# Last attention layer: two batches per output projection, and its context normalised during the second layer

**Profiler page.** The page is one execution under the profiler, slowest core; times in us unless marked ns, Lnnn a source line. Parts: engine busy times, 40 slices in busy tenths (PEclk is TensorE's granted clock), DMA queues, the critical chain, the costliest instruction groups (busy, mean ns, idle before and its releaser), DMA issues.

```text
span 2102.1 us, 33446 instructions
## 1 busy us (share of the span) xinstructions
PE 1744.2 (83%) x11420; PEld 974.9 (46%) x11420; DVE 1440.9 (69%) x2550; ACT 1037.6 (49%) x1531; POOL 521.7 (25%) x269
## 2 busy tenths in 40 slices
PE   6999999699999794667767677775767999999997
PEld 3666566466666441334333333343333444444443
DVE  3666665265656434999999999996236787777752
ACT  3565566266666432555555555554234554444530
POOL 3000040000000001677666676675010000000000
PEclk9999999599999795888888878887687999999996
DMA  3101140000000003110110110100000000000000
GB/s 98 45 31 44 44 108 31 15 16 16 29 15 0 1 0 82 30 35 2 34 35 0 35 33 2 35 20 1 0 0 24 14 8 15 15 15 15 0 1 5
DMA packets 18620, 49.85 MB, mean 24 GB/s; under 512 B 3317, under 2 KB 10534, under 8 KB 18520
## 3 DMA queue, kind: packets, MB, share of 16 engines
q1 hardware_dynamic: 15496, 41.21, 6.0%
q0 software_dynamic: 3024, 7.40, 1.3%
HBM read 42.24 MB, written 6.37 MB: 23 GB/s over the span
## 4 chain that ended last, share of the span: by engine, by line
PE 62%; DVE 14%; issue 14%; ACT 4%; DMA 2%; POOL 2%; DVEq 1%; SPq 1%; ACTq 0%; POOLq 0%
PE PS L865 8%; PE TR L742 8%; PE PS L726 6%; DVE m L2076 4%; PE PS L1040 4%; PE PO L760 4%; PE PM L893 4%; PE PO L893 4%; PE PS L897 3%; PE PS L694 3%; PE PS L1257 2%; DVE VV L2080 2%; PE PS L689 2%; PE PM L1245 2%; DMA CT<-ctx_transposed 2%
## 5 line engine op out<-in xcount | busy, mean ns | idle before, releaser
L1040 PE MATMUL PS<-KTT,QP 128*128 128x500 f32 x336 | 242.5, 881 | 136.0 <-ACT ST L1563 118.1
L605 POOL TENSOR_SCALAR ST<-ST,limit 128x1500 f32<-128x1500 f32 x56 | 227.8, 4068 | 216.6 <-DVE limit L2140 216.6
L742 PE MATMUL TR<-ident,ST 112*125 112x112 f32 x1536 | 222.6, 281 | 1.5 <-issue 0.8
L742 PEld LDWEIGHTS TR<-ident,ST 112*125 112x125 f32 x1536 | 194.2, 191 | 61.0 <-issue 59.1
L1387 ACT ACTIVATE ST<-TR 125x448 f32<-125x448 f32 x256 | 138.8, 543 | 153.3 <-PE TR L742 153.3
L1040 PEld LDWEIGHTS PS<-KTT,QP 128*128 128x128 f32 x336 | 88.7, 279 | 258.0 <-issue 150.0
L2076 DVE MAX8 m<-VV 128x8 f32<-128x750 f32 x224 | 202.8, 926 | 0.0
L1378 ACT ACTIVATE ST<-ST,least_r 112x1500 f32<-112x1500 f32 x128 | 196.7, 1537 | 6.8 <-DVE least_r L1780 6.7
L609 POOL TENSOR_TENSOR ST<-ST 128x1500 f32<-128x1500 f32 x56 | 188.8, 3371 | 15.7 <-POOL ST L605 15.7
L1472 ACT ACTIVATE ST<-PS 125x448 f32<-125x448 f32 (+1 forms) x208 | 112.8, 544 | 155.6 <-PE PS L865 155.6
L865 PE MATMUL PS<-QP,KTT 128*125 128x448 f32 (+1 forms) x416 | 178.8, 567 | 4.0 <-ACT ST L1472 3.4
(11 more groups left out here) (331 smaller groups left out, 3028.2 us busy)
## 6 DMA issues: line engine op xcount, KB each, us to landing
NAT<-in_ctx SPq DMA_DIRECT2D x20, 750.0 KB
CT<-ctx_transposed SPq DMA_DIRECT2D x12, 750.0 KB, 10.5
ctx_transposed<-CT SPq DMA_DIRECT2D x8, 750.0 KB, 3.3
big<-in_L_ffn_W POOLq DMA_DIRECT2D x2, 2048.0 KB, 12.7
ST<-in_ctx SPq DMA_DIRECT2D x4, 750.0 KB
ST<-ctx_transposed SPq DMA_DIRECT2D x4, 750.0 KB, 4.4
big<-in_L_ffn_We POOLq DMA_DIRECT2D x2, 1024.0 KB, 13.5
ST<-in_L_xattn_Wkv SPq DMA_DIRECT2D x8, 128.0 KB, 2.6
```

Of the source, the lines that this page charges most:

```text
L605: pool.tensor_scalar(P[:, k % 2, :], SC[:, k % 2, :], limit[:, k % 2:k % 2 + 1], None, ALU.is_ge).then_inc(S("reached"), 1)
L742: mm = pe.transpose(TR[0:CK, (k + r) % 2, m * PAIR:(m + 1) * PAIR], RP[0:PAIR, k % RING, c * CK:(c + 1) * CK], ident[0:PAIR, 0:PAIR])
L1040: mm = pe.matmul(PS[:, n, 0:500], QP[:, par, 128 * j:128 * j + 128], KTT[:, par, n * 500:(n + 1) * 500], start=True, stop=True)
```

**Old kernel.**

| what | us |
|---|---|
| median of 3 executions | 2099.99 (2095.11 to 2100.63) |
| the profiled execution, its own time | 2103.91 |
| its span in the trace | 2102.1 |
| TensorE matmuls busy | 1744.2 (83%) |
| VectorE busy | 1440.9 (69%) |
| ScalarE busy | 1037.6 (49%) |
| GpSimd busy | 521.7 (25%) |
| last attention, 1692.6 to 1750.4: TensorE / VectorE / ScalarE / GpSimd busy | 57.80 / 43.54 / 27.88 / 2.97 |

**Task.**

```python
def _L3_xattn_ref(x, latents, ln1_w, ln1_b, ln2_w, ln2_b, Wq, Wkv, Wo):  # x: ctx_1024 (8, 1500, 128)
    xn = _layernorm(x, ln1_w, ln1_b)          # (x - mean) * rsqrt(var + eps) * w + b
    latn = _layernorm(latents, ln2_w, ln2_b)
    q = latn @ Wq
    kv_input = jnp.concatenate([xn, latn], axis=1)
    k, v = jnp.split(kv_input @ Wkv, 2, axis=-1)
    ...                                        # 16 heads of 64
    weight = softmax(einsum('bhld,bhnd->bhln', q * scale, k * scale))
    out = einsum('bhln,bhnd->bhld', weight, v) # (8, 56, 1024)
    return out @ Wo
```

**Modification.** The context is normalised by GpSimd during the second attention layer, with four operations over a whole batch (subtract, multiply, multiply, add), stored to a new tensor in HBM (`ctx_normal`), and loaded from there in the last layer instead of the raw context. The inverse deviations are made earlier, before the recurrent part of the first layer. VectorE does no normalising in the last layer. The outputs of two batches stand side by side in `QB` (64 columns for the first, 56 for the second, the 8 between them zero), and one set of 16 matmuls with 120 stationary columns projects both, after every fourth unit. The second batch's rows are copied from partitions 64 to 119 before they are added.

```diff
-        QB = sb("QB", [D, NH, HQ])
+        QB = sb("QB", [D, NH, 2, HQ])
 # SyncE, second layer, for each batch
+            def keep(b):
+                stand(sp, S("weighted1"), b + 1)
+                sp.dma_start(normal[bass.ds(b, 1), :, :, :].rearrange("a p c d -> p (a c) d"),
+                             NAT[:, :, :]).then_inc(S("normal_saved"), 16)
+                stand(sp, S("normal_saved"), 16 * (b + 1))
...
                     stand(sp, S("ct_used1"), b - 1)
                     transposed(b, CTS[1][par], f"ct_in1{par}")
+                    keep(b - 2)
+                    context(b - 1, NAT[:, :, :], "nat_in1")
 # SyncE, last layer
-                context(b, NAT[:, :, :], "nat_in3")
+                sp.dma_start(NAT[:, :, :], normal[bass.ds(b, 1), :, :, :].rearrange("a p c d -> p (a c) d"))\
+                  .then_inc(S("nat_in3"), 16)
 # GpSimd, second layer
+                def normalise(b):
+                    stand(pool, S("nat_in1"), 16 * (b + 1))
+                    for k, (by, op) in enumerate((
+                            (cmv[:, bass.ds(b * CH, CH), 0:1].to_broadcast([CK, CH, D]), ALU.subtract),
+                            (crs[:, bass.ds(b * CH, CH)].rearrange("p (c a) -> p c a", a=1)
+                             .to_broadcast([CK, CH, D]), ALU.mult),
+                            (w1B[0:CK, :].rearrange("p (a d) -> p a d", a=1).to_broadcast([CK, CH, D]), ALU.mult))):
+                        pool.tensor_tensor(NAT[:, :, :], NAT[:, :, :], by, op).then_inc(S("normal1"), 1)
+                        stand(pool, S("normal1"), 3 * b + k + 1)
+                    pool.tensor_tensor(NAT[:, :, :], NAT[:, :, :],
+                                       b1B[0:CK, :].rearrange("p (a d) -> p a d", a=1).to_broadcast([CK, CH, D]),
+                                       ALU.add).then_inc(S("weighted1"), 1)
...
+                        if layer == 1:
+                            normalise(2 * i + par - 2)
                         stand(pool, S(f"s_ready{layer}"), TILES_B * (2 * i + par - 1))
                         build(2 * i + par, par)
 # TensorE, last layer
-                def project(b):
-                    y = TR[0:NQ, 0, 128:256]
+                def project():
+                    y = TR[0:HQ + NQ, 0, 128:256]
                     for h in range(NH):
-                        mm = pe.matmul(y, O3[:, h, :], M3[:, h, :], start=(h == 0), stop=(h == NH - 1))
+                        mm = pe.matmul(y, QB[:, h, :, :].rearrange("p a q -> p (a q)")[:, 0:HQ + NQ], M3[:, h, :],
+                                       start=(h == 0), stop=(h == NH - 1))
-                    complete = s % 2 == 1 and not (isinstance(u, int) and u < 3)
+                    complete = s == 5
 # VectorE, last layer
-                def normalise(cnt, b):        # 12 tensor_scalar on NAT
-                def weight(cnt, b):           # 2 tensor_tensor on NAT
+                def add(cnt, pair):
+                    dve.wait_ge(S("y_ready3"), pair + 1 + PRIME)
+                    xb = [X[:, bass.ds(2 * pair + a, 1), :].rearrange("p a d -> p (a d)") for a in range(2)]
+                    dve.tensor_tensor(xb[0], TR[0:NQ, 0, 128:256], xb[0], ALU.add).then_inc(S("tail3"), 1)
+                    moved = cnt.mark(dve.tensor_copy(ZS[0:NQ, 0, :], TR[HQ:HQ + NQ, 0, 128:256]))
+                    dve.wait_ge(chain, moved)
+                    dve.tensor_tensor(xb[1], ZS[0:NQ, 0, :], xb[1], ALU.add).then_inc(S("tail3"), 1)
...
-                normalise(cnt, 0)
-                weight(cnt, 0)
-                normalise(cnt, 1)
```

More of the change, by code:

```diff
@@ L139, in mark @@
         return self.base + self.k
-MARKS = 34
+MARKS = 33
 class Ring:
@@ L167, in blocks_per, with megakernel @@
     return (FF1, FF2)[which] // 128
-def megakernel(nc, A, scratch, out):
+def megakernel(nc, A, scratch, normal, out):
     ctx = ExitStack()
@@ L275, in megakernel @@
         SB = SUB[:, 2, :]
-        O3 = QB[:, :, 0:NQ]
         pm = sb("pm", [PAIR, 2])
@@ L424, in _ @@
             sp.wait_ge(S("nat_used0"), NB + PRIME)
+            def keep(b):
[3 more added lines that the diff above has]
+                stand(sp, S("normal_saved"), 16 * (b + 1))
             transposed(0, CTS[1][0], "ct_in10")
             transposed(1, CTS[1][1], "ct_in11")
+            context(0, NAT[:, :, :], "nat_in1")
             with sp.Fori(0, NB // 2 - 1) as i:
@@ L431, in _ @@
                     transposed(b, CTS[1][par], f"ct_in1{par}")
+                    keep(b - 2)
+                    context(b - 1, NAT[:, :, :], "nat_in1")
+            keep(NB - 2)
+            context(NB - 1, NAT[:, :, :], "nat_in1")
+            keep(NB - 1)
             sp.wait_ge(S("ct_used1"), NB)
@@ L462, in _ @@
             for name in ("nat_used0", "nat_used2", "v3_ready", "xt_made", "k_ps2", "w3_turned", "w3_folded", "scores_out",
-                         "tail2", "tr_used2", "p_ready2", "tail0", "tail1", "tail3"):
+                         "tail2", "tr_used2", "p_ready2", "tail0", "tail1", "tail3", "y_ready3"):
                 pool.sem_inc(S(name), PRIME)
@@ L519, in queries @@
                 build(1, 1)
+                if layer == 1:
+                    pool.wait_ge(S("w_l3s"), 16 * 4)
+                    pool.wait_ge(S("crs_made"), 1)
                 with pool.Fori(1, NB // 2) as i:
                     for par in range(2):
+                        if layer == 1:
+                            normalise(2 * i + par - 2)
                         stand(pool, S(f"s_ready{layer}"), TILES_B * (2 * i + par - 1))
                         build(2 * i + par, par)
+                if layer == 1:
+                    normalise(NB - 2)
+                    normalise(NB - 1)
             load(colat["bv"], column(A["L0_xattn_bv"]), "w_l0")
@@ L627, in _ @@
             pool.wait_ge(S("moe_done"), 2)
-            pool.wait_ge(S("w_l3s"), 16 * 4)
+            link(pool.memset(QB[:, :, :, :], 0.0))
             pool.wait_ge(S("xn_ready"), 8)
@@ L644, in keys_queries, with values @@
                                  Q3[:, :, bass.ds(b * NQ, NQ)]).then_inc(S("v3_ready"), 1)
+            def values(b, par):
                 if not isinstance(b, int):
@@ L648, in keys_queries @@
                     .then_inc(S("v3_ready"), 1)
-                stand(pool, S("values_made3"), b + 1)
+                stand(pool, S("nat_in3"), 16 * (b + 1))
                 pool.tensor_copy(V3[0:CK, par, 0:CH, :], NAT[:, :, :]).then_inc(S("v3_ready"), 1)
-            keys_queries(0, 0)
-            keys_queries(1, 1)
+            for b in range(2):
+                keys_queries(b, b)
+                values(b, b)
             with pool.Fori(1, NB // 2) as i:
                 for par in range(2):
-                    keys_queries(2 * i + par, par)
+                    b = 2 * i + par
+                    keys_queries(b, par)
+                    values(b, par)
         @block.tensor
@@ L857, in prepare @@
                         if g == 0:
-                            pe.wait_ge(S("values_made3"), b + 1)
+                            pe.wait_ge(S("nat_in3"), 16 * (b + 1))
                         for i in range(3):
@@ L947, in slot @@
                     if drain:
-                        pe.wait_ge(S("tail3"), NB - 1 + PRIME)
+                        pe.wait_ge(S("tail3"), NB - 2 + PRIME)
                     if not second:
@@ L957, in slot @@
                         pe.wait_ge(out_made, u - 1 + 2 * PRIME)
-                        project(b - 1)
+                        project()
                     prep = not (last or drain) and not (isinstance(b, int) and b == NB - 1)
@@ L970, in slot @@
                         pe.wait_ge(out_made, u + 2 * PRIME)
-                        project(NB - 1)
+                        project()
                 ring = Ring(0, 0)
@@ L1645, in _ @@
             std_act(1)
+            act.wait_ge(S("nat_used0"), NB + PRIME)
+            act.activation(crs[:, :], cmv[:, :, 1], ACT.Sqrt, bias=epst[0:CK, :]).then_inc(S("cstd_ready"), 1)
             piece = rows_act(1, start="early")
@@ L1704, in _ @@
             act.nop().then_inc(S("xnt_ready"), 1)
-            act.wait_ge(S("cmv_ready"), 1)
-            act.activation(crs[:, :], cmv[:, :, 1], ACT.Sqrt, bias=epst[0:CK, :]).then_inc(S("cstd_ready"), 1)
             for h in range(NH):
@@ L1895, in unit_dve @@
                 out_made = S("out_made3")
-                def normalise(cnt, b):
[L1899 to L1905, removed]
-                def weight(cnt, b):
[L1909 to L1916, removed]
                 def size(c):
@@ L1968, in shift, with output @@
                     ins.then_inc(S("shifted3"), 1)
-                def output(cnt, u, b, up):
+                def output(cnt, u, pair, half, up):
                     o = (PO, PM)[up][:, 0:UNIT]
                     dve.wait_ge(S("sums_spread3"), u + 1)
-                    if not (isinstance(u, int) and u < 2):
-                        stand(dve, S("y_ready3"), b)
```

(23 more changed lines are left out.)

**Predicted.** TensorE was taken to bound the last attention, with projections in its chain. Gains of 12.4, 7.9, 2.2 and 1 us, less costs of 1 and 2 us, made 20.5 us: 2079 us predicted, range 2069 to 2091 us.

**After the run.** Change in run time: -1.7%.

The changed kernel took 2063.11 us (median of four runs, 2057.52 to 2067.48); the kernel before, on the same chip, 2098.03 us. The ratio is 0.9832, with a 95% interval of 0.9803 to 0.9862: 35 us faster. The forecast was 2079 us with a range of 2069 to 2091 us, so the direction was right and the gain was 1.7 times the forecast.

A forecast was written before the change was run, and what follows sets the result against it.

The forecast's parts named there:

- the projection of batch 6: Last attention layer: counted among the seven projections of 3.63 us each, with only the last at 6.33 us.
- The start of the layer: Start of the last layer: gains of 7.9 us wait, 2.2 us maxima and 1 us clock, 11.1 us.
- the transposes no longer wait for VectorE's three normalising steps: Start of the last layer: TensorE's wait of 3.83 + 1.77 + 1.77 us, 7.9 us with gaps, all goes.
- the normalising of the next batch delays the first maxima: Start of the last layer: normalising batch 1 puts two more 1.10 us maxima in the chain, 2.2 us gained.
- a shorter idle time keeps the clock up: Start of the last layer: less idle time may keep TensorE's clock up, 1 us gained.
- The projections: Last attention: eight projections become four, 31.7 us before and 19.3 us after, 12.4 us gained.
- with 120 stationary columns a projection gets slower: Last attention: matmul instructions nearer 132 ns than 113 ns, some 4.2 us per projection instead of 3.63 us.
- The cost at the end: End of the last layer: the copy and the second addition give back about 1 us.
- The cost elsewhere: Outside the last layer: 1 us for slower VectorE instructions beside GpSimd, 1 us for the earlier reciprocal.
- The earlier reciprocal before the recurrence: First layer, before the recurrence: making the reciprocal earlier costs 1 us.
- VectorE's normalising inside the loop cost nothing: Last attention's loop: VectorE's normalising hides behind TensorE, so removing it there gains nothing.
- The strongest counter-case: Second layer: GpSimd and VectorE hinder each other, TensorE held 4 us per batch, 32 us; about 2111 us; slower-by-over-0.3% chance 0.04.

**Why the prediction was too cautious.**

Main cause of the measured outcome. TensorE sets the length of the last attention, and the change takes two things out of its chain: four of eight projections (12.6 us in the loop and 6.0 us behind it) and the wait at its start, with what hung on that wait (18.0 us). The traces differ by 36.5 us over the last layer and by 0.1 us before it; the medians differ by 35 us. With the paired projection alone the kernel took 2083.3 us and with the normalising moved alone 2074.8 us, against 2098.2 us before. The forecast named both parts rightly and sized them too small: 20.5 us in all. The step that failed most is what the wait at the start does to TensorE's clock, put at 1 us and worth at least 6.0; the next is the projection of batch 6 in the last unit, put at 3.63 us and worth 6.8. Here is where the other 16 us lie, going by the traces.

**The start of the layer: forecast 11.1 us, measured 18.0.** Three terms.

- That the transposes no longer wait for VectorE's three normalising steps was given as 7.9 us. Right: 7.8 us.
- That the normalising of the next batch delays the first maxima was given 2.2 us. It is worth 3.3 to 4.1 us. In the kernel before, the scores that the last long maximum needs had been copied out at 1595.8 us, and it started at 1599.1 us: 3.3 us. From the other side, with an idle wait put into the changed kernel and no normalising behind it, transposes to maximum's transposes took 17.86 us, and with the normalising 21.97 us before: 4.1 us, though the clock was low for longer in the latter. The forecast counted the maxima that stood behind the normalising and left out that VectorE first waits 8 us for the next batch's context to land.
- That a shorter idle time keeps the clock up was given 1 us, a size that no row gave it. This is the step that failed most: it is 6.0 us if the normalising is counted at 4.1, and more if at 3.3. The granted clock reads 1.00 before the wait, 0.73 in its 7.8 us and 0.50 (1.2 GHz) in the 9 us after it; it falls again twice before 1622 us. By rows: transposes with the copy behind them 3.3 instead of 2.2 us, scores 13.1 instead of 10.2 us, and 3.7 us less from the maximum's transposes on. Putting an idle wait of 10.8 us back into the changed kernel brought 4.0 us of this back (2.3 us directly behind the wait, 1.7 us later). Some 2.0 us belong to another fall, behind a second idle stretch of 5.5 us that the late maxima made: four transposes and four score matmuls take 1.08 and 2.99 us there instead of 0.64 and 1.51. No run isolates it. Nor is all of this sure to return when a wait is filled: with the same wait of 10.8 us filled by matmuls of TensorE the clock stayed at 1.00 through it, fell twice later on, and the kernel took 2074.7 us, as with the idle wait (2075.0). What the change did is to leave neither the wait nor the falls: the clock reads 1.00 all through. The Trainium skill says of this, in "TensorE: Matmul & The Clock Gate", section "What's actually happening", that the low clock is the default and activity releases it; the readings of 1.00 before and 0.50 behind the idle stretch agree.
- One cost was in no term: in the changed kernel GpSimd's copy of the values (1.47 us) falls on the last long maximum, which takes 1.99 us instead of 1.09. With it the rows close: 7.8 + 3.3 + 7.8 - 0.9 = 18.0 us, with the clock at 7.8 us.

**The projections: forecast 12.4 us less 1 us at the end, measured 18.6.** Three terms.

- That with 120 stationary columns a projection gets slower, 4.2 us like the transposes at 132 ns each, was wrong. 32 instructions take 3.49 us with 120 columns and 3.63 us with 56, in otherwise equal loops. So the slower rate of the transposes did not come from how many stationary columns they have. This mis-sized three projections by 0.7 us each, and the last by 0.4.
- A projection in the loop costs more than its own 3.63 us: the values matmuls behind it took 4.15 instead of 3.96 us, and a batch without one is 3.85 us shorter (53.93 against 57.78 us). With six before and three after in the loop, the two terms make 3.4 us.
- The forecast counted batch 6's projection among those of 3.63 us. It stood in the last unit, where there are no scores to cover the wait for VectorE's outputs, and it ran at a falling clock in 5.37 us. Taking it out shortened that stretch by 6.8 us, 3.2 us more than forecast. Where one projection per batch was kept and the clock stayed up (3.70 us for it, in the run with the normalising moved alone) the same stretch took 20.98 us, against 15.86 us without: 5.1 us of the 6.8 are the work and the wait, the other 1.7 are clock.

The cost at the end, for a copy and a second addition, was forecast at about 1 us. From the last projection's end to the next transpose are 0.65 us more than before, and 0.2 us more lie behind it. What the clock does in these last stretches differs from trace to trace: with the pairing alone the kernel gained 3.6 us behind the loop, and not 6.0.

**The cost elsewhere: forecast 2 us, measured none.** GpSimd's four operations per batch take 99 us (forecast about 110), 88 of them between 420 and 690 us, inside the second layer. From the first to the last of VectorE's 64 custom operations there are 281.8 us before, 281.9 us in the changed kernel, and 281.9 us with the pairing alone, where GpSimd does none of the new work. The earlier reciprocal before the recurrence is not seen either, but a cost of 1 us there could not be: the two traces reach the last layer within 0.1 us of each other, while traces with the same instructions up to that point were 10.9 us apart. That these two agree so well is luck, and it is why their difference, 36.4 us, lies so near to that of the medians.

Together: 6.9 + 7.1 + 2.0 = 16.0 us. That VectorE's normalising inside the loop cost nothing, as forecast, was confirmed from both sides: a batch without a projection takes 53.93 us with it and without it, and one with a projection of 56 columns 57.8 us. The strongest counter-case, GpSimd holding up the second layer, did not occur.

**What to carry to other kernels.**

Price a wait of the bottleneck engine not only by its length but by the rate of the matmuls behind it: read the granted clock of the windows after the idle time, and take the matmul durations from either side. Price each instance of a repeated step where it stands: the projection that cost 3.85 us in the loop's body cost 6.8 us in the last unit, where nothing covered its wait. An operation that is done ahead, like the normalising of the next batch here, brings its own wait with it: what stood behind it on VectorE was delayed until its data had landed, not only by its 3.16 us. And when runs of the same instructions differ by 10 us, compare the part that the edit touches, from one instruction that both kernels have to another, before you read a cause into a median.

**What the runs showed of the hardware.**

- Wider stationary operands cost nothing here. At the high clock the time per projection instruction was 109 ns with 120 stationary columns (3.49 us for 32) and 113 ns with 56 (3.63 us), with 128 moving columns in both, although a weight load took 144 ns (mean) with 56 columns and 183 ns (median) with 120. In the last projection, at a granted clock of 0.55 to 0.60, the 32 took 6.07 and 6.33 us with 56 columns and 6.28 and 6.69 us with 120.
- VectorE's `tensor_tensor` with both inputs in SBUF is slowed by GpSimd copies beside it, and they by it. In the added wait five equal operations took 1.51 to 2.89 us each, 10.64 us together, while GpSimd copied; a GpSimd copy of 128x56 that takes 0.23 us in the kernels before and after took 1.47 us. In the changed kernel a maximum of 1.09 us took 1.99 us beside a GpSimd copy. The Trainium skill, "GPSIMD Engine Reference", section "Specifications", says that the two engines share SBUF interfaces and contend when the VectorE instruction has two SBUF inputs; this agrees. In the second layer, with GpSimd busy 95.6 us of 270, VectorE's longer operations, each with an input in PSUM, did not change (custom operation 1721 ns in both traces).
- A fall of the clock was postponed rather than avoided. With 11 matmuls filling the added wait of 10.8 us the clock stayed at 1.00 through it, and fell 16 us later, to 0.75, behind 3.2 us of idle time; in the changed kernel 3.15 us of idle time at the same place left it at 1.00. Why one did and the other did not is open.
